# Expert results scattered home by GpSimd in the list stage, and loaded as plain blocks in the last stage

## What was changed

A row of the list gets two more columns (258 for 256): the row's home, a place in a second part of `routed` that is ordered by choice, block and token, and its gate. Since the two copies of a row differ in these columns, all first-choice scatters are issued before the second-choice ones, and GpSimd rewrites the two columns in groups of 4 blocks. In the list stage GpSimd reads the home and the gate of each tile's rows (two operations on 128x1), ScalarE multiplies the result by the gate as it copies it from PSUM, and GpSimd scatters it home by indirect DMA, in place of the store from SyncE. Padding rows go to their own list place. In the last program SyncE loads the two blocks of results in one plain DMA per block, GpSimd adds them, and VectorE adds the sum to `x`; the stages' lags get one shorter.

```diff
@@ first program, SyncE
-        def store_pairs(e):
-            sp.wait_ge(yg_done, e + 1)
-            sp.dma_start(routed[e * P:(e + 1) * P], yg[:, e % YG]).then_inc(yg_out[e % YG], 16)
...
+        for e in range(XG, TILES):
+            load_pairs(e)
@@ first program, VectorE, end of route_places
-            then(dve.tensor_scalar(weight[:, 0:2], weight[:, 0:2], 1.0, 0.5, ALU.add, ALU.mult))
+            dve.tensor_scalar(rows[:, :, D + 1], weight[:, 0], 1.0, 0.5, ALU.add, ALU.mult).then_inc(marked, 1)
+            dve.tensor_scalar(second[:, :, 1], weight[:, 1], 1.0, 0.5, ALU.add, ALU.mult).then_inc(marked, 1)
@@ first program, GpSimd
         pool.wait_ge(placed, 1)
+        pool.wait_ge(marked, 5)
         pool.wait_ge(zeroed, 3 * 16)
+        def scatter(b, k, done):
+            pool.indirect_dma_start(out=pairs, out_offset=bass.IndirectOffsetOnAxis(ap=place[:, k, b:b + 1], axis=0),
+                                    in_=rows[:, b], in_offset=None).then_inc(done, 16)
         for b in range(NB):
-            for k in range(2):
-                pool.indirect_dma_start(out=pairs, out_offset=bass.IndirectOffsetOnAxis(ap=place[:, k, b:b + 1], axis=0),
-                                        in_=w[:, b], in_offset=None).then_inc(scattered, 16)
+            scatter(b, 0, first_sent[b // GROUPS])
+        for g in range(NB // GROUPS):
+            pool.wait_ge(first_sent[g], GROUPS * 16)
+            pool.tensor_copy(rows[:, g * GROUPS:(g + 1) * GROUPS, D:RW], second[:, g * GROUPS:(g + 1) * GROUPS]).then_inc(marked, 1)
+            pool.wait_ge(marked, 6 + g)
+            for b in range(g * GROUPS, (g + 1) * GROUPS):
+                scatter(b, 1, scattered)
+        def read_home(e):
+            pool.wait_ge(xg_in[e % XG], 16 * (e // XG + 1))
+            if e >= 4:
+                pool.wait_ge(yg_done, e - 3)
+            pool.tensor_copy(share[:, e % 4], xg[:, e % XG, D + 1:D + 2]).then_inc(named, 1)
+            if e >= 4:
+                pool.wait_ge(yg_out[(e - 4) % YG], 16 * ((e - 4) // YG + 1))
+            pool.tensor_scalar(home[:, e % 4], xg[:, e % XG, D:D + 1], below[:, e:e + 1], None, ALU.max).then_inc(named, 1)
+        def send_home(e):
+            pool.wait_ge(yg_done, e + 1)
+            pool.wait_ge(named, 2 * e + 2)
+            pool.indirect_dma_start(out=routed, out_offset=bass.IndirectOffsetOnAxis(ap=home[:, e % 4], axis=0),
+                                    in_=yg[:, e % YG], in_offset=None).then_inc(yg_out[e % YG], 16)
+        for e in range(-2, TILES):
+            if e + 2 < TILES:
+                read_home(e + 2)
+            if e >= 0:
+                send_home(e)
@@ first program, ScalarE, copy_pairs
-            act.activation(yg[:, e % YG], psY[e % 2][:, 0:D], ACT.Copy).then_inc(yg_done, 1)
+            act.wait_ge(named, 2 * e + 1)
+            act.activation(yg[:, e % YG], psY[e % 2][:, 0:D], ACT.Identity, scale=share[:, e % 4]).then_inc(yg_done, 1)
@@ second program, SyncE
+        def load(b):
+            sp.dma_start(gathered[:, b], routed[TILES * P:].rearrange("(k b p) d -> b p k d", k=2, b=NB)[b]).then_inc(gathered_in[b], 16)
+        for b in range(NB):
+            load(b)
@@ second program, VectorE
-                dve.scalar_tensor_tensor(out=x[:, b], in0=gathered[:, b, k], scalar=weight[:, k, b:b + 1], in1=x[:, b],
-                                         op0=ALU.mult, op1=ALU.add).then_inc(mixed[u], 1)
+            dve.wait_ge(paired[u], t + 1)
+            dve.tensor_tensor(x[:, b], gathered[:, b, 0], x[:, b], ALU.add).then_inc(mixed[u], 1)
...
-        steps(dve, NB, [(7, c_tstats), (8, c_var), (7, c_taggr), (4, c_max), (8, c_y1), (8, c_y2), (0, c_mix(0)), (1, c_stats), (0, c_mix(1)), (2, c_h), (1, c_aggr),
-                        (4, c_inv), (9, c_x3)])
+        steps(dve, NB, [(6, c_tstats), (7, c_var), (6, c_taggr), (3, c_max), (7, c_y1), (7, c_y2), (0, c_mix), (0, c_stats), (1, c_h), (0, c_aggr),
+                        (3, c_inv), (8, c_x3)])
@@ second program, GpSimd (the gathers are gone)
+        def c_pair(t, u):
+            b = 2 * t + u
+            pool.wait_ge(gathered_in[b], 16)
+            pool.tensor_tensor(gathered[:, b, 0], gathered[:, b, 0], gathered[:, b, 1], ALU.add).then_inc(paired[u], 1)
...
-        steps(pool, NB, [(0, c_rstd), (0, c_gather), (2, c_prob), (5, c_trstd), (5, c_xc)])
+        steps(pool, NB, [(0, c_pair), (1, c_rstd), (3, c_prob), (6, c_trstd), (6, c_xc)])
```

More of the change, by code:

```diff
@@ L33 @@
 XG, YG = 3, 3
-AHEAD = 3
+RW = D + 2
+GROUPS = 4
 WTOTAL = 15
 WEIGHED = 10
-GATHERED = 4
 LAT = 64
@@ L143, in program @@
         small = [whole.sb(name, shape) for name, shape in SMALL]
[L144 to L148, removed]
+        pairs = nc.dram_tensor("pairs", (TILES * P, RW), F32, kind="Internal").ap()
+        routed = nc.dram_tensor("routed", (TILES * P + 2 * NB * P, D), F32, kind="Internal").ap()
+        late = (kept, late_w, wabs_part, wscale, small, late_in, pairs, routed)
         with ExitStack() as part:
@@ L159, in first_layers @@
     ln, gn = Norm(core, "ln"), Norm(core, "gn")
-    v, late_w, wabs_part, wscale, small, late_in, place, weight, pairs, routed = late
-    w = late_w[:, 0:2].rearrange("p i (b d) -> p (i b) d", b=NB // 2)
-    used = 0
+    v, late_w, wabs_part, wscale, small, late_in, pairs, routed = late
+    flat = late_w[:].rearrange("p i n -> p (i n)")
+    rows = flat[:, 0:NB * RW].rearrange("p (b r) -> p b r", r=RW)
+    w = rows[:, :, 0:D]
+    used = NB * RW
     def beside_w(n):
@@ L167, in beside_w @@
         used += n
-        return late_w[:, 2, used - n:used]
+        return flat[:, used - n:used]
     w_raw = beside_w(2 * WSTEP).rearrange("p (u n) -> p u n", u=2)
@@ L184, in first_layers @@
     thr = sb("thr", [P, 2, 3], F32, s2)
-    zeros = sb("zeros", [P, D // 2], F32, s2)
+    place = sb("place", [P, 2, NB], U32, s2)
+    weight = sb("weight", [P, 3, NB], F32, s2)
+    second = sb("second", [P, NB, 2], F32, s2)
+    below = sb("below", [P, TILES], F32, s2)
+    share = sb("share", [P, 4, 1], F32, s2)
+    home = sb("home", [P, 4, 1], U32, s2)
     earlier = sb("earlier", [P, P], BF16, s2)
     onesb = sb("onesb", [P, P], BF16, s2)
-    tiles = sb("tiles", [P, TILES], I32, s2)
     mask = sb("mask", [P, NB + 1, NE], BF16, s2)
     expert = sb("expert", [1, TILES], I32, s2)
+    numbers = mask[:].rearrange("p b e -> p (b e)").bitcast(I32)[:, 0:TILES]
     s3 = ExitStack()
@@ L215, in first_layers @@
     act_lo = sb("act_lo", [UH, 2, 2, P], F32R, s5)
-    xg = sb("xg", [P, XG, D], F32, s5)
     xg_hi, xg_lo = h2_hi[:, 0:2], h2_lo[:, 0:2]
@@ L220, in first_layers @@
     wfirst = sb("wfirst", [P, 512], BF16, s5)
+    xg = sb("xg", [P, XG, RW], F32, s5)
+    zeros = xg[:, XG - 1, 0:RW // 2]
     spare = v[:].rearrange("p b d -> p (b d)")
@@ L292, in first_layers @@
     gathered_T = sem("gathered_T")
+    named = sem("named")
+    marked = sem("marked")
+    first_sent = [sem(f"first_sent{g}") for g in range(NB // GROUPS)]
     ghi_done = sem("ghi_done")
@@ L384, in _ @@
         for i in range(3):
-            rows = pairs.rearrange("(p n) (k d) -> p (n k) d", p=P, k=2)
-            sp.dma_start(rows[:, 2 * TILES // 3 * i:2 * TILES // 3 * (i + 1)],
-                         zeros[:].unsqueeze(1).to_broadcast([P, 2 * TILES // 3, D // 2])).then_inc(zeroed, 16)
+            blank = pairs.rearrange("(p n) (k d) -> p (n k) d", p=P, k=2)
+            sp.dma_start(blank[:, 2 * TILES // 3 * i:2 * TILES // 3 * (i + 1)],
+                         zeros.unsqueeze(1).to_broadcast([P, 2 * TILES // 3, RW // 2])).then_inc(zeroed, 16)
         for dst, (src, _) in zip(small, SMALL):
@@ L396, in load_pairs @@
                 sp.wait_ge(gathered_T, e - XG + 1)
+                sp.wait_ge(named, 2 * (e - XG) + 2)
             sp.dma_start(xg[:, e % XG], pairs[e * P:(e + 1) * P]).then_inc(xg_in[e % XG], 16)
-        def store_pairs(e):
-            sp.wait_ge(yg_done, e + 1)
-            sp.dma_start(routed[e * P:(e + 1) * P], yg[:, e % YG]).then_inc(yg_out[e % YG], 16)
-        sp.wait_ge(scattered, 2 * NB * 16)
+        sp.wait_ge(scattered, NB * 16)
         for e in range(XG):
             load_pairs(e)
[L406 to L410, removed]
+        for e in range(XG, TILES):
+            load_pairs(e)
         for k in range(YG):
@@ L493, in route_first @@
         def route_first():
+            dve.wait_ge(marked, 3)
             dve.memset(mask[:, NB], 0.0)
@@ L520, in route_places @@
             dve.wait_ge(counts_done, 1)
-            then(dve.tensor_scalar(ntile[:, 0], psN[:, NE * NB:NE * (NB + 1)], 1.0 / P, 0.5 - 0.5 / P, ALU.mult, ALU.add))
-            then(dve.tensor_scalar(ntile[:, 1], ntile[:, 0], ROUND, -ROUND, ALU.add, ALU.add))
+            then(dve.tensor_scalar(ntile[:, 0], psN[:, NE * NB:NE * (NB + 1)], (P - 1) / 2, None, ALU.add))
+            then(dve.tensor_scalar(ntile[:, 1], ntile[:, 0], P * ROUND, -P * ROUND, ALU.add, ALU.add))
```

(35 more changed lines are left out.)

## The computation

```python
# first feed-forward part, on the normalised x
logits = xf @ gate_w.T
probs = softmax(logits)
weights, indices = top_k(probs, 2)
weights = weights / weights.sum(-1, keepdims=True)
combine = einsum('tk,tke->te', weights, one_hot(indices, 8))
h = silu(xf @ w_gate[e]) * (xf @ w_up[e])          # for every expert e
out = einsum('teh,ehd,te->td', h, w_down, combine)
out = out + sigmoid(xf @ shgate_w)[:, None] * shared_expert(xf)
x = x + out
# second attention part begins with the norm of this x
x = x + L1_xattn(layernorm(x), ctx)
x = x + L1_ffn(layernorm(x))
```

## Baseline

| | before |
|---|---|
| time, median of 3 runs | 519.22 us |
| profiled execution, its own time | 523.9 us |
| its span | 522.2 us |
| TensorE busy | 412.7 us (79%) |
| VectorE busy | 356.0 us (68%) |
| ScalarE busy | 250.7 us (48%) |
| GpSimd busy | 206.8 us (40%) |
| scatters into the list (L673), 32 | 30.9 us on GpSimd, 965 ns each |
| gathers of the results (L1207), 32 | 34.8 us on GpSimd, 1087 ns each |
| stores of the tiles (L401), 39 of 128 KB | 1.7 us from issue to landing |
| loads of the tiles (L397), 39 of 128 KB | 2.2 us from issue to landing |
| TensorE busy in 250 to 300 us (list stage) | 49.98 of 50 us |
| VectorE busy in 350 to 365 us (second attention) | 14.62 of 15 us |

### One profiled run, no edit

The page is one execution under the profiler, slowest core; times in us unless marked ns, Lnnn a source line. Parts: engine busy times, 40 slices in busy tenths (PEclk is TensorE's granted clock), DMA queues, the critical chain, the costliest instruction groups (busy, mean ns, idle before and its releaser), DMA issues. The chain is left out here.

```text
span 522.2 us, 8981 instructions
## 1 busy us (share of the span) xinstructions
PE 412.7 (79%) x2431; PEld 329.9 (63%) x2439; DVE 356.0 (68%) x1067; ACT 250.7 (48%) x636; POOL 206.8 (40%) x282
## 2 busy tenths in 40 slices
PE   4877757778998999979999933878879637887784
PEld 3766646667897999969999922555556312554452
DVE  2434248986575444567797514799999976999993
ACT  2343424443132333545556511655555416898984
POOL 4444469996106772000000028888855430011100
PEclk9999968995588999999999975989899967999998
DMA  5445301113927322743333313211100000000000
GB/s 180 130 139 150 99 21 32 33 37 87 286 67 228 117 100 72 248 156 117 118 112 122 92 58 95 71 42 40 50 13 0 2 0 1 21 31 32 21 32 31
DMA packets 40634, 42.84 MB, mean 82 GB/s; under 512 B 4474, under 2 KB 37866, under 8 KB 40202
## 3 DMA queue, kind: packets, MB, share of 16 engines
q1 hardware_dynamic: 33946, 26.46, 16.7%
q0 software_dynamic: 3328, 9.06, 5.5%
q10 hardware_dynamic: 3312, 6.75, 4.3%
HBM read 25.73 MB, written 16.52 MB: 81 GB/s over the span
## 5 line engine op out<-in xcount | busy, mean ns | idle before, releaser
L745 ACT ACTIVATE silu_g<-bank 128x176 f32<-128x176 f32 x71 | 22.5, 317 | 65.7 <-PE bank L886 65.6
L886 PE MATMUL bank<-wu_hi,h_hi 128*128 (+1 forms) x142 | 51.1, 360 | 1.4 <-DVE h_lo L559 1.4
L543 DVE TENSOR_TENSOR act_f<-silu_g,bank 128x176 f32<-128x176 f32 x71 | 23.7, 336 | 40.4 <-ACT silu_g L745 40.0
L886 PE MATMUL bank<-wu_lo,h_hi 128*128 (+1 forms) x142 | 46.7, 329 | 0.0
L886 PE MATMUL bank<-wu_hi,h_lo 128*128 (+1 forms) x142 | 46.7, 329 | 0.0
L904 PE MATMUL bank<-wd_hi,act_hi 88*128 (+1 forms) x142 | 46.0, 324 | 0.3 <-issue 0.2
L1202 POOL MEMSET roundc<- 128x1 f32 x1 | 0.1, 99 | 110.0 <-POOLq L83 110.0
L673 POOL DMA_INDIRECT pairs<-late_w,place x32 | 30.9, 965 | 29.7 <-DVE place L530 20.3
L904 PE MATMUL bank<-wd_lo,act_hi 88*128 (+1 forms) x142 | 39.9, 281 | 0.0
L904 PE MATMUL bank<-wd_hi,act_lo 88*128 (+1 forms) x142 | 39.9, 281 | 0.0
L1207 POOL DMA_INDIRECT gathered<-routed,place x32 | 34.8, 1087 | 8.6 <-issue 8.6
(11 more groups left out here) (202 smaller groups left out, 1290.1 us busy)
## 6 DMA issues: line engine op xcount, KB each, us to landing
pairs<-zeros SPq DMA_DIRECT2D x3, 1664.0 KB, 13.0
xg<-pairs SPq DMA_DIRECT2D x39, 128.0 KB, 2.2
routed<-yg SPq DMA_DIRECT2D x39, 128.0 KB, 1.7
late_w<-in_wpack ACTq DMA_DIRECT2D x20, 176.0 KB
x<-in_x SPq DMA_DIRECT2D x16, 128.0 KB, 2.4
late_w<-in_ctxT SPq DMA_DIRECT2D x16, 128.0 KB, 2.3
kept<-in_ctx SPq DMA_DIRECT2D x1, 2048.0 KB, 12.5
out<-x SPq DMA_DIRECT2D x16, 128.0 KB, 1.7
```

The lines of the kernel that those rows point to most:

```text
L543: dve.tensor_tensor(act_f[:, u], silu_g[:, u], psU[u][:, HE:2 * HE], ALU.mult).then_inc(act_done, 1)
L745: act.activation(silu_g[:, u], psU[u][:, 0:HE], ACT.Silu).then_inc(silu_done, 1)
L886: mm = pe.matmul(psU[u][:, 0:2 * HE], xt[:, c], gate_up(wt, c, e), start=(n == 0), stop=(n == 5))
```

## A guess before measuring

TensorE was taken to pace the list stage, and VectorE to be nearly always busy in the last stage's steady part. The terms 1.5 - 4.5 - 7.5 + 4 - 2.5 = -9 us gave 510 us, range 502 to 518.

## Measured

The kernel now needs 4.6% more time.

The kernel with the change takes 543.82 us (median, 542.67 to 544.77) against 519.22 us before: 1.046 times as long, 95% interval 1.041 to 1.051. Run again beside the experiments it took 545.67 us against 518.95 us (1.050, 1.041 to 1.059). The ratios compare only executions in the faster of the two states that the chip shows, so they can differ a little from the quotient of two medians.

A forecast was written before the change was run, and what follows sets the result against it.

The forecast's parts named there:

- The list stage stays as long as it was, since GpSimd's 1.7 to 1.9 us per tile are under TensorE's 2.13.: List stage: one scatter (0.96 us plus 0.30 issue) and two small operations (0.2 to 0.3 us each) fit under TensorE's pace.
- The scatters of the rows start a little later, which their lead over the first tile absorbs.: Before the first list tile: row scatters start slightly later, absorbed by their lead; no size was given.
- The end of the list stage grows by 1.5 us, since the last store becomes an indirect one.: End of list stage: the last store becomes indirect, adding about 1.5 us.
- 4.5 us saved at the start of the last program by plain loads.: Last stage's start: TensorE's 10.60 us wait for the first normalised block falls to an estimated 6 us, 4.5 us saved.
- 7.5 us saved by the dropped mixing: Last stage, steady part: VectorE loses one of two mixing operations per block, 16 x 0.47 = 7.5 us saved.
- 4 us given back in the hold of VectorE's one-column operation: Last stage, steady part: GpSimd's new 0.71 us add may lengthen the hold, up to 11 us for 16 blocks; 4 taken.
- 2.5 us saved by the shorter pipeline: Last stage's drain: deepest lag 8, not 9, gives some 2.5 us.
- The rival: List stage: GpSimd needs 2.4 us per tile, 39 tiles lose 0.27 each; 528 us with full hold; slower by over 1%: 0.14.

## Afterwards

### Why the prediction was wrong

510 us were predicted, with 502 to 518 as the range, and 543.82 us measured. The main cause of the slower kernel is that the tiles of the list reach TensorE late. TensorE's waits for them rose from 2.0 to 16.6 us, and behind the long ones it worked for a few us at a granted clock of 0.50 of full speed. Two faults make the waits; they are separate, and both are shown by repairing them. The first is the fill, three DMAs that write blank rows over the list before the scatters into it may start: with rows of 258 columns it goes in pieces of 516 bytes and lands in 27.7 us a DMA instead of 13.0. The second is that a list buffer is loaded again only after GpSimd has read the homes in it (the places where the results of its rows go), which in GpSimd's queue comes behind the scatter of an earlier tile's results.

With the fill put back to 512-byte pieces alone the kernel took 530.4 us, and with the homes read four tiles ahead of the scatter instead of two 529.8 us, beside 520.0 us for the kernel before. With both it took 517.7 us, where the change alone took 545.7 us and the kernel before 519.0 us on the same chip; the waits for list tiles were then down to 1.0 us.

- *"The list stage stays as long as it was, since GpSimd's 1.7 to 1.9 us per tile are under TensorE's 2.13."* This step failed most: the stage went from 89.1 to 100.7 us. 7.3 us of that are more waiting of TensorE inside the stage, and 4.3 us are the same work at a lower clock (busy 90.0 us for 85.7, mean granted clock 0.94 for 1.00), which the prediction had at nothing. The sum itself was fair. Undisturbed, the scatter takes 1.05 us and the two small operations 0.20 and 0.29 us, and with the homes read earlier the same work fits into 88.4 us. But a sum of busy times does not see order. The load of a tile waited for GpSimd's read of the homes three tiles before, and that stood in the queue behind the scatter of the tile six before, which waits for that tile's result. Before, the load of a tile was issued behind the store of the tile seven before, on SyncE, and waited for no read on GpSimd. The new round left no room. One tile was taken up at 245.35 us, and the load of the tile six later was issued at 256.92 us; with the median 2.0 us to arrive that is 13.6 us, where six tiles take TensorE 12.8 us at its pace of 2.13 and 14.1 us at the average of the stage. So a late operation on GpSimd, or a load slower than the median, became a wait of TensorE. Where VectorE quantises weights (266 to 300 us), GpSimd's scatter takes up to 1.5 us and its small operations up to 0.9 us. The Trainium skill, page "GPSIMD Engine Reference", section "Key points", says that GpSimd shares its SBUF interfaces with VectorE and contends with VectorE's operations that have two SBUF inputs or use a two-port mode. The longer operations agree (a scatter of 1.50 us beside VectorE's two-input operation at 289 us), though no run took the quantising away.
- *"The scatters of the rows start a little later, which their lead over the first tile absorbs."* Wrong: counted from the first unit of the shared expert they started 9.5 us later (24.3 us for 14.8), and TensorE waited 5.9 us for the first tile. The prediction put no price on the fill, whose bytes grew by 0.8%. With 512-byte pieces the scatters started 1.7 us later than before the change (16.5 us), which the lead did absorb: that part was right. The Trainium skill, page "DMA: Bandwidth & Descriptors", section "How a descriptor splits into AXI transactions", has a piece split at 256-byte boundaries, with a short transaction for the rest and a longer way where the start is off a boundary. That agrees in direction; its example of 576 bytes goes from 18 beats to 25 by a start off the boundary, 1.4 times, much less than the factor of 2.1 measured here on writes to DRAM.
- *"The end of the list stage grows by 1.5 us, since the last store becomes an indirect one."* It grew by 5.0 us (from the copy of the last result to the start of the last program 9.9 us for 4.9); with the results stored by SyncE again it took 5.0 us. The transfer itself makes 0.9 us of that: data moved until 2.9 us after the last copy began, where it had been 2.0 us. The larger part was left out: after the change 7.0 us pass with no DMA data moving before the next program starts (327.0 to 334.0 us), before it 2.9 us with next to none (306.3 to 309.2 us). What fills that time isn't shown.
- *"4.5 us saved at the start of the last program by plain loads."* Right: 5.0 us (12.1 to 7.1 us), with TensorE's wait for its first block down from 10.60 to 5.65 us.
- *"7.5 us saved by the dropped mixing, 4 us given back in the hold of VectorE's one-column operation, 2.5 us saved by the shorter pipeline."* The sum of 6 us saved came out as 1.0 us lost in the second attention. The mechanism of the hold was right and its size too small: over the 16 blocks it grew by 5.2 us. In the steady part it grew by 0.66 us a block (1.23 to 1.89), nearly the 0.72 us of GpSimd's add, which is more than the 0.53 us that the mixing on VectorE gave (two operations of 0.47 us became one of 0.41). VectorE was busy 91.8 us in the second attention before and 91.7 after. With the add moved to VectorE the operation was back at 1.16 us and the second attention took 102.2 us instead of 104.6. No run shows the 2.5 us of the shorter pipeline.
- *The rival, in which GpSimd's small operations take 0.57 us each and set the pace of the list stage,* was on the right side for the wrong reason: they take 0.20 and 0.29 us, and TensorE was kept waiting by the order, not by the amount of work.

What is left of the change with both faults mended is nothing that the times show: 4.9 us won at the start of the last program are lost at the end of the first, and the 2.5 us that the list stage got shorter (86.6 for 89.1 us) stand against a second attention 1.6 us longer (105.2 for 103.6 us).

### What to carry to other kernels

When work is moved into the queue of an idle engine, follow the round that a buffer makes through that queue, from load to reload, and compare it with the pace times the number of buffers; a sum of busy times below the pace does not show that it fits. A wait of the engine that sets the pace can cost more than its length: look at the granted clock behind it. When a DRAM row is widened by a few columns, every DMA that touches it has new pieces: look at their size and start, above all in a fill that others wait for. And an add moved from VectorE to GpSimd is not free for VectorE where it lands next to an operation of VectorE that GpSimd's operations hold up. At the end of a program, count not only the last transfer but also the time until the next program starts.

### What the runs showed of the hardware that was not expected

- A fill of DRAM by 516-byte pieces took 2.1 times as long to land as one by 512-byte pieces in the kernel before (27.7 against 13.0 us for 1.7 MB). With only the fill changed to such pieces, the DMA engines moved 268 GB/s during it for 141. Size and alignment of the pieces were changed together, so the runs do not tell which of them counts.
- A VectorE operation on 64x1 was held for 1.89 us, through three GpSimd operations back to back (0.54, 0.72 and 0.72 us); it did not get in between them. A fourth that followed at once (0.54 us) did not hold it. Why the third let go isn't shown.
- A program that ends with indirect scatters from GpSimd needed 9.9 us from its last result to the start of the next one, with plain stores from SyncE 4.9 and 5.0 us. The data of the last scatters had moved 7.0 us before that start.
- Behind waits of 2.98 and 2.80 us in the list stage TensorE's granted clock fell from 1.00 to 0.50 (the 1.2 GHz level), for 2.4 us (236.0 to 238.4) and 3.0 us (297 to 300), and a matmul that took 0.28 us ahead of them took 0.41 to 0.42.
